# Quantised feed-forward: second norm's bias of the fourth tile of each block added by VectorE in place of GpSimd

**Trace summary.** One profiled execution on the slowest core, in us unless ns is written; L12 is line 12 of the kernel. 1 busy time (PEld: TensorE's weight loads), 2 busy tenths in 40 slices (PEclk: granted clock), 3 DMA queues, 4 the chain that ended last, 5 costly groups with the idle time before them and its releaser, 6 DMA issues. The chain is left out here.

```text
span 1908.1 us, 37265 instructions
## 1 busy us (share of the span) xinstructions
PE 1433.8 (75%) x9237; PEld 1174.5 (62%) x9247; DVE 1320.1 (69%) x4612; ACT 777.9 (41%) x1945; POOL 778.9 (41%) x872
## 2 busy tenths in 40 slices
PE   4999969897899999948745554486443884876876
PEld 3788757776899999946533332365433663544554
DVE  3888767785555555559968887587774554785786
ACT  2777723332333333312237888454222331332322
POOL 1222136765244444421139999311564664110110
PEclk9999979999999999979976666598555997796555
DMA  5111001113211111123300000122212222331000
GB/s 221 40 44 38 12 19 39 44 41 76 78 52 54 52 54 53 51 71 114 107 1 1 0 0 0 34 88 87 76 37 60 75 72 65 100 100 39 23 33 34
DMA packets 95261, 104.18 MB, mean 55 GB/s; under 512 B 12757, under 2 KB 70759, under 8 KB 94281
## 3 DMA queue, kind: packets, MB, share of 16 engines
q1 hardware_dynamic: 78512, 67.58, 12.0%
q0 software_dynamic: 12928, 26.60, 4.2%
q10 hardware_dynamic: 3736, 9.07, 1.4%
HBM read 69.66 MB, written 33.54 MB: 54 GB/s over the span
## 5 line engine op out<-in xcount | busy, mean ns | idle before, releaser
L1901 POOL DMA_INDIRECT routed_back<-i_result,i_dest x140 | 135.1, 965 | 208.4 <-ACT i_result L1994 185.0
L2027 DVE TENSOR_TENSOR i_hid<-i_silu,i_bank_u 128x512 f32<-128x512 f32 x140 | 96.3, 688 | 149.3 <-ACT i_silu L1989 149.3
L1394 POOL DMA_INDIRECT routed_rows_in<-f_rows,f_row_slot x128 | 126.6, 989 | 71.1 <-issue 60.0
L1989 ACT ACTIVATE i_silu<-i_bank_g 128x512 f32<-128x512 f32 x140 | 83.7, 598 | 139.6 <-PE i_bank_u L1952 139.6
L1963 PE MATMUL i_bank_y<-down_sb,i_hid 128*128 x1120 | 136.5, 275 | 0.3 <-issue 0.3
L1963 PEld LDWEIGHTS i_bank_y<-down_sb,i_hid 128*128 128x128 f32 x1120 | 130.4, 192 | 0.6 <-issue 0.6
L1952 PE MATMUL i_bank_g<-i_x_hi,i_mine 128*128 128x256 f32 x560 | 114.2, 296 | 2.5 <-DVE i_x_lo L2015 2.5
L1952 PE MATMUL i_bank_u<-i_x_hi,i_mine 128*128 128x256 f32 x560 | 107.6, 285 | 0.0
L2022 DVE CAST i_mine<-f_parts 128x2048 fp32r x70 | 85.7, 1226 | 10.6 <-PEq L1531 10.2
L1636 ACT ACTIVATE f_silu<-f_bank_g 128x512 f32<-128x512 f32 x64 | 38.3, 598 | 128.8 <-PE f_bank_u L1573 128.8
L1807 POOL DMA_INDIRECT routed_back<-j_result,j_dest x72 | 70.5, 979 | 46.1 <-issue 21.8
(11 more groups left out here) (408 smaller groups left out, 4544.1 us busy)
## 6 DMA issues: line engine op xcount, KB each, us to landing
i_rows<-routed_rows_in SPq DMA_DIRECT2D x70, 129.0 KB
b_returned_y<-routed_back SPq DMA_DIRECT2D x32, 256.0 KB, 3.5
j_rows<-routed_rows_in SPq DMA_DIRECT2D x72, 64.5 KB
x_sb<-in_x SPq DMA_DIRECT2D x16, 256.0 KB, 2.8
a_ctxT<-in_ctxT SPq DMA_DIRECT2D x16, 256.0 KB, 2.7
b_ctxT<-in_ctxT SPq DMA_DIRECT2D x16, 256.0 KB, 2.8
c_ctxT<-in_ctxT SPq DMA_DIRECT2D x16, 256.0 KB, 2.8
c_ctx<-in_ctx SPq DMA_DIRECT2D x16, 256.0 KB, 2.8
```

The lines of the kernel that those rows point to most:

```text
L1394: pool.indirect_dma_start(out=self.r.rows_in, out_offset=bass.IndirectOffsetOnAxis(ap=index, axis=0), in_=rows[:, c, p, t, :], in_offset=N ...
L1901: pool.indirect_dma_start(out=routed.back, out_offset=bass.IndirectOffsetOnAxis(ap=dest[:, q, a:a + 1], axis=0), in_=result[:, q % 2, a, : ...
L1989: act.activation(silu[:, k, :, :], bank_g[k][:, :].rearrange("p (a n) -> p a n", a=2), ACT.Silu).then_inc(silu_done, 1)
L2027: dve.tensor_tensor(hid[:, p, k, :, :], silu[:, k, :, :], bank_u[k][:, :].rearrange("p (a n) -> p a n", a=2), ALU.mult)\
```

**Old kernel.**

| what | value |
|---|---|
| time, median of 3 runs | 1909.8 us (1907.34 to 1913.86) |
| time of the profiled execution | 1909.97 us |
| span in its trace | 1908.1 us |
| PE busy in the span | 1433.8 us (75%) |
| DVE (VectorE) busy | 1320.1 us (69%) |
| ACT (ScalarE) busy | 777.9 us (41%) |
| POOL (GpSimd) busy | 778.9 us (41%) |
| from 1000 to 1200 us of the span: POOL busy | 189.89 us |
| the same 200 us: DVE, ACT, PE busy | 166.24, 161.85, 110.33 us |

**Computes.**

```python
def bitlinear(x, w, b):
    dqx = x + stop_gradient(act_quant_fake(x) - x)       # scale = 127 / max|x| of each token
    dqw = w + stop_gradient(weight_quant_fake(w) - w)
    return einsum('btd,hd->bth', dqx, dqw) + b

h = layernorm(x, ln1_w, ln1_b)
h = bitlinear(h, w1, b1)                                 # 128 -> 512
h = gelu(h, approximate=False)
h = layernorm(h, ln2_w, ln2_b)                           # 512 wide: the multiply by ln2_w and the addition of ln2_b
out = bitlinear(h, w2, b2)                               # 512 -> 128
x = x + out
```

**Change tried.** GpSimd no longer adds `ln2_b` to the fourth tile of a block; it only multiplies that tile by `ln2_w`. VectorE waits for that multiply in `hidden_scales`, adds `ln2_b` to the tile, raises a new semaphore `last_u_done`, waits for GpSimd's three other additions and for its own, and then reduces as before. The order of all other instructions is unchanged.

```diff
@@ hidden_affine (GpSimd)
                     pool.wait_ge(norm_done, m + 1)
                     pool.tensor_tensor(u[:, p, t, :], u[:, p, t, :], res.row("L1_ffn_ln2_w"), ALU.mult).then_inc(weighed_done, 1)
-                    pool.wait_ge(weighed_done, m + 1)
-                    pool.tensor_tensor(u[:, p, t, :], u[:, p, t, :], res.row("L1_ffn_ln2_b"), ALU.add).then_inc(u_done, 1)
+                    if t < TB - 1:
+                        pool.wait_ge(weighed_done, m + 1)
+                        pool.tensor_tensor(u[:, p, t, :], u[:, p, t, :], res.row("L1_ffn_ln2_b"), ALU.add).then_inc(u_done, 1)
@@ hidden_scales (VectorE)
-                dve.wait_ge(u_done, s * TB + TB)
+                dve.wait_ge(weighed_done, s * TB + TB)
+                dve.tensor_tensor(u[:, p, TB - 1, :], u[:, p, TB - 1, :], res.row("L1_ffn_ln2_b"), ALU.add).then_inc(last_u_done, 1)
+                dve.wait_ge(u_done, (s + 1) * (TB - 1))
+                dve.wait_ge(last_u_done, s + 1)
                 dve.tensor_reduce(amax_h[:, :], u[:, p, :, :], AX_X, ALU.max, apply_absolute_value=True).then_inc(hamax_done, 1)
```

More of the change, by code:

```diff
@@ L2405, in phase_quantised_ffn @@
              "weighed_done", "u_done", "hamax_done", "hstep_done", "hqs_done", "f2_done", "hround_done", "hT_ps", "hT_done",
-             "o_ps", "sum_done", "x_done")
+             "o_ps", "sum_done", "x_done", "last_u_done")
     (ident16_done, pack_done,
@@ L2411, in phase_quantised_ffn @@
      weighed_done, u_done, hamax_done, hstep_done, hqs_done, f2_done, hround_done, hT_ps, hT_done,
-     o_ps, sum_done, x_done) = (sem(f"h_{n}") for n in names)
+     o_ps, sum_done, x_done, last_u_done) = (sem(f"h_{n}") for n in names)
     def low_half(words):
```

**Outcome.** Run time went up by 0.69%.

| | before | changed kernel |
|---|---|---|
| time, median | 1910.53 us (6 runs, 1905.09 to 1913.86) | 1923.0 us (6 runs, 1920.44 to 1924.9) |
| profiled execution, and its span | 1909.97 us, 1908.1 us | 1924.78 us, 1922.9 us |
| 1000 to 1200 us of the span: POOL busy | 189.89 us | 168.00 us |
| the same 200 us: DVE, ACT busy | 166.24, 161.85 us | 180.85, 149.37 us |

The ratio is 1.0069, with a 95% interval of 1.0052 to 1.0087: the change made the kernel 0.7% slower, some 13 us.

A forecast was written before the change was run, and what follows sets the result against it. The prediction took GpSimd as the limit of the quantised feed-forward, with VectorE just behind and becoming the limit after the change. Terms of +7.5, 0 and -1.5 gave +6.0 us on 1909.8: 1915.8 us, range 1910.5 to 1920.0.

The forecast's parts named there:

- VectorE starts the add at once, and GpSimd's saving is slack: Steady block: GpSimd's fourth-tile multiply ends at 1075.06, before VectorE's shift at 1075.64; GpSimd's 1.09 us saving gains nothing.
- The add costs 1.25 us and 0.08 for its gaps, against a wait of 0.70 that ends: VectorE's new add in a steady block: 1.33 us with gaps, estimated from the residual add's 0.69 to 1.35, minus 0.70.
- A steady block changes by +0.63 us, and twelve of them by +7.5: Steady blocks of the quantised feed-forward: 1.33 - 0.70 = +0.63 us each, +7.5 us over twelve.
- Three later blocks change by nothing, and the last one gains 1.5 us: Three later blocks, VectorE already waiting about 2.1 us: 0; last block, GpSimd's chain loses a 1.09 us add: -1.5 us.
- At the strongest, the add slips between GpSimd's operations at 0.69 us: Strongest case for no slowdown: steady block within 0.1 us of 13.9, only the end's gain left, time 1909 us.

**Why the prediction had the direction right and the size wrong.**

**The main cause.** The change made the kernel slower, from 1910.5 to 1923.0 us (ratio 1.0069, 1.0052 to 1.0087), because it put two waits for GpSimd's running instruction into VectorE's chain, which became the limit of the stage. One is in the added instruction itself: `tensor_tensor` with both inputs in SBUF took 1.42 us in the median, against 0.69 us in the blocks where no GpSimd instruction was running at its start. The other is in an instruction that the change does not touch: the quantisation step of the block, a `tensor_scalar` on 128x4 elements, went from 0.25 to 0.94 us, because the block's reduce now ends in the middle of a GpSimd instruction. With that step alone computed by a `tensor_reduce` (its clamp at 1e-5 left out) the changed kernel took 1914.1 us; the same edit in the kernel before changed nothing that can be measured (1908.4 against 1909.9 us). With the added instruction alone replaced by a one-input reduce of the same size (the bias left out) it took 1908.0 us, and with both edits 1904.8 us. The two waits are not independent: without the add's wait the block's reduce ended beside the end of a GpSimd instruction again, and the step was short (0.17 to 0.23 us) in ten of the first twelve blocks, so that this one edit gave back the whole loss. The add's wait comes first, and the step's follows from it.

The point can be read at one block of the changed kernel. The step starts inside GpSimd's instruction and ends with it:

```profile
1101.90 1.09 POOL L2447 TENSOR_TENSOR h_u<-h_u,rows_sb 128x512 f32<-128x512 f32 x1
1102.07 0.94 DVE L2660 TENSOR_SCALAR h_step_h<-h_amax_h 128x4 f32<-128x4 f32 x1
```

This holds beyond the one block. In the four traced kernels that compute the step by `tensor_scalar`, it met a GpSimd instruction on 128x512 in 57 blocks, and ended 0.02 to 0.03 us behind that instruction each time. VectorE's two-input adds on 128x512 met one 82 times in all traces, and ended 0.55 us behind it each time.

The Trainium skill, page "SBUF — State Buffer", section "Who interferes with whom", describes an exclusive lock: whichever of GpSimd's instruction and a VectorE instruction with two SBUF inputs, or in a two-port mode as `tensor_scalar` can be, comes first has the shared pair for the whole instruction, and `tensor_reduce` never contends on this chip. For GpSimd's instructions on 128x512 the traces agree: the step as `tensor_scalar` took up to 1.11 us, as `tensor_reduce` 0.16 us in all sixteen blocks. For its small `pow` on 128x4 they do not: a two-input add that started 0.17 to 0.82 us into the 1.02 us of its record took 0.69 us each time, and here the measurement decides.

**"VectorE starts the add at once, and GpSimd's saving is slack": right.** Between 1000 and 1200 us fourteen waits of VectorE for GpSimd, 12.7 us in all, became one of 0.9 us, in front of the add, and GpSimd now waits 26.6 us there for VectorE's variance.

**"The add costs 1.25 us and 0.08 for its gaps, against a wait of 0.70 that ends": nearly right.** The add took 1.35 us in the mean of the first twelve blocks, and the wait that ended was 0.71 us (the 0.63 us that the prediction read is that of one block). From the end of the shift to the reduce these blocks spent 1.43 us, against 0.71 before: +0.72 us, where +0.63 was forecast.

**"A steady block changes by +0.63 us, and twelve of them by +7.5": this is the step that failed.** It took the rest of VectorE's chain as fixed. A steady block changed by +1.27 us, from 13.89 to 15.16, and twelve by 15.3 us in the profiled executions. The term left out is the step's 0.69 us (0.94 - 0.25). The other instructions that wait for GpSimd moved too, but nearly cancelled: the residual add was 0.16 us shorter in a block, the quantisation step of the first norm, also a `tensor_scalar` on 128x4, 0.13 us longer. The trace of the kernel before already held the long step: in two late blocks, where the blocks were spaced otherwise, it took 0.94 us.

```profile
1203.24 0.94 DVE L2656 TENSOR_SCALAR h_step_h<-h_amax_h 128x4 f32<-128x4 f32 x1
```

**"Three later blocks change by nothing, and the last one gains 1.5 us": near in the sum, not in the place.** From the thirteenth reduce to the next stage the kernel gained 1.1 us, but in two equal parts: 0.56 us between the fourteenth and the fifteenth reduce, and 0.56 us between the fifteenth and the sixteenth. From the sixteenth on both kernels took 11.63 us.

**"At the strongest, the add slips between GpSimd's operations at 0.69 us": it did so only in the last three blocks.** There VectorE waited for the fourth tile's multiply and started the add as that ended. In the thirteen others it took 1.18 to 1.75 us.

The forecast of 1915.8 us (1910.5 to 1920.0) missed by 7 us. Twelve times the step's 0.69 us are 8.3 us, and 1915.8 + 8.3 = 1924.1.

**What stays open.** With the add on neither engine (the fourth tile's bias left out) a block took 13.63 us, only 0.25 us less than before. The step then took 0.62 to 0.98 us, while the residual add, which now met GpSimd's `pow`, fell from 1.35 to 0.69 us in the median, and VectorE waited longer for ScalarE (9.7 us between 1010 and 1190 us, 5.9 before). How much a block could gain if nothing of it waited for GpSimd was not isolated.

**What to carry to other kernels.**

When work moves from GpSimd to VectorE while GpSimd stays busy, price the new instruction at the rest of the GpSimd instruction that it meets plus the tail behind it (here 0.55 us for a two-input add of 128x512, 0.02 to 0.03 us for a `tensor_scalar` of 128x4), and then do the same for every later VectorE instruction of a kind that waits for GpSimd: the move shifts where they start. Look in the profile for small VectorE instructions whose longest duration is several times their shortest; each is a wait that can appear on the path when the phase changes. A form that does not wait, here a `tensor_reduce` with a constant column in place of a 128x4 `tensor_scalar` (it leaves out the clamp), was worth 8.9 us in the changed kernel and nothing in the one whose phase already fitted.

**What the runs showed of the hardware.**

A small VectorE instruction does not have a small wait. A `tensor_scalar` of four elements per partition waited up to about 0.9 us for a GpSimd `tensor_tensor` of 128x512, and the trace books that wait as busy time, with nothing in brackets: 1.11 us at the longest, 0.17 us at the shortest. `RECIPROCAL` on the same 128x4 data stayed at 0.18 us, also where it ran inside a GpSimd add of 128x512 (1096.60 us of the changed kernel with the step by `tensor_reduce`), and that step stayed at 0.16 us.

GpSimd's small `pow` on 128x4 elements takes 1.02 us by its record in the trace, but it did not hold VectorE for that long. In four of the kernels the residual add of 128x512 met it 42 times, 0.17 to 0.82 us after its start, and took its undisturbed 0.69 us each time. In the block below GpSimd's next multiply was the one to wait: 1.33 us instead of 1.09. The timeline of the changed kernel with the step by `tensor_reduce`:

```profile
1097.27 1.02 POOL L2428 TENSOR_TENSOR h_r<-h_var,minus_half 128x4 f32<-128x4 f32 x1
1097.95 0.69 DVE L2678 TENSOR_TENSOR x_sb<-x_sb,rows_sb 128x512 f32 x1
1098.26 1.33 POOL L2445 TENSOR_TENSOR h_u<-h_u,rows_sb 128x512 f32<-128x512 f32 x1
```

So the residual add, too, changed its price with its place in time: 1.35 us in the median of the kernel before, 1.17 in the changed one, 0.69 here.
